# Whole experts of one batch between the stages of the other batch's chain

## The chip, the cores and the metric

One NeuronCore of a Trainium2 chip runs the whole program. The metric is the device time in microseconds of one execution, the median of several runs.

## The reference

Four transformer layers over x of 2 batches x 1024 tokens x 256 features, with a context of 77 tokens per batch. All of it is f32:

```
x += tanh(g) * attention0(LN(x), ctx);  x += tanh(g) * experts0(LN(x))   # 8 experts + 1 shared, 256->1024->256, erf gelu, top 2
x += tanh(g) * attention1(ctx, LN(x));  x += tanh(g) * linear1(LN(x))    # keys from ctx and tokens; 8 linear experts, top 2
x += tanh(g) * cosine2(LN(x), ctx);     x += tanh(g) * (mlp2 + peer2)    # gated MLP; product keys: 1024 tiny experts, top 8 of 64x64
x += tanh(g) * attention3(LN(x), ctx);  x += tanh(g) * experts3(LN(x))   # 8 experts, 256->1024->256, top 2
```

## The kernel before, in words

X stays in SBUF, as do its normalised and transposed columns (XT, split in a high and a low part). A batch has 8 tiles of 128 tokens, in two chunks of four tiles. Most products are three matmuls on split operands (`product`, L1064 to L1068); the down projections of the experts marked plain (layer 0 of batch 1 and layer 3 of batch 0) are f32 matmuls instead (L1481).

The order of all work is written by `timeline()`. It puts phases of jobs into numbered slots, with a rank in each slot, and each engine (TensorE, VectorE, ScalarE, GpSimd, and SP for the loads) goes through that one list in order and runs its part of each phase. A wait in an engine's queue holds all that the list has behind it on that engine.

The slots of the kernel before are these:

- Batch 0: tokens and attention of layer 0 (slots 2 to 21), routers (to 30), then the 9 experts of layer 0 at 16 slots each (31 to 175). Attention of layer 0 for batch 1 stands among them.
- `middle(0)` from slot 175 to 291: keys of layer 1 (`keys1`, `query1`), pairs of heads (`pair1`, `out1`, 187 to 204), tokens and router, linear experts (214 to 246), cosine attention of layer 2 (249 to 263), gated part (`mlp`, 267 to 291). Nothing of the other batch stands here. This is called the chain below.
- From slot 291: the 9 experts of layer 0 for batch 1 (`experts(0, 1)`, to 435), beside `product_keys(0)`: 8 tiles of `peer`, a tile each 14 slots, 17 phases each, then attention of layer 3 for batch 0, its tokens and routers (410 to 438).
- `middle(1)` from 442 to 560, then the 8 experts of layer 3 for batch 0 (560 to 688) beside `product_keys(1)`, with 13 slots per tile, and attention of layer 3 for batch 1 (672 to 692).
- The 8 experts of layer 3 for batch 1 from slot 706, alone.

An expert has 8 steps for each of two chunks. A step is an up projection (phase f), the gelu on ScalarE (L1801), and two slots later the down projection (phase 16 + f) into two accumulator banks, `acc`. The last one's sums are added to X by VectorE (L2263); only then may the next chunk's down projection begin. The up projections use the two banks of `up_ring`. The pairs of layer 1 and the cosine attention write all four of these banks.

A `peer` tile: query and scores on TensorE (phases 0 to 2), copy of the scores to SIM (L1831), selection and dense weights on VectorE in phases 3 to 13 (L2302 to L2404), in the last of these also the products with the weights `pd`; then the weighting (phase 14, L2408), transposes (15), the product with `pu` (16, L1566) and the addition to X (L2412). The scores of the next tile may be copied to SIM when the dense weights of this one are done (`at["scratch"]`).

ScalarE holds one table of functions at a time. Going from one function to another of another table shows as ACT_TABLE_LOAD.

## Time and profile before

| | us |
|---|---|
| median of 3 runs | 3224.45 |
| lowest, highest | 3221.0, 3229.43 |
| the profiled execution | 3224.73 |
| its span, first to last instruction | 3222.9 |
| PE, DVE, ACT busy | 2839.8, 1948.1, 1320.2 |
| mean granted clock of PE | 0.928 |

PE is TensorE, PEld its weight loads, DVE is VectorE, ACT ScalarE, POOL GpSimd, SP the queue for loads. PEclk is the clock that the throttle granted, as a share of 2.4 GHz. In the table by stretches each engine has its busy time and the number of its instructions in brackets. A busy PE is not PE at its peak: matmuls are pipelined, their starts stand closer than their durations. Idle before an instruction stands in brackets with the instruction that ended it.

### The profile page before, as it was taken

Reading aid. Unit: us, or ns where it says so; the run is one execution under the profiler, and the core shown is the slowest. Engines: PE = TensorE matmul, PEld = TensorE weight load, DVE = VectorE, ACT = ScalarE, POOL = GpSimd, SP = SyncE. Lnnn points to the kernel's source line nnn. Section 1 sums busy time; section 2 is a strip of 40 time slices with the busy share of each in tenths; the row PEclk is TensorE's granted clock in tenths of the full one; section 3 lists DMA queues with packets and bytes.
Section 4 is the critical chain, followed back from the end, with each engine's and each line's share of the span. In section 5 each row is a group of like instructions: output and inputs, shape, how many; then the busy total and the mean of one; then the engine's idle time right before and its main releaser. Section 6 shows DMA issues by size and latency. Waiting matters only on the chain.

```text
span 3222.9 us, 44670 instructions
## 1 busy us (share of the span) xinstructions
PE 2839.8 (88%) x16824; PEld 2384.8 (74%) x16824; DVE 1948.1 (60%) x4541; ACT 1320.2 (41%) x2166; POOL 186.7 (6%) x234
## 2 busy tenths in 40 slices
PE   5899999787886899999997787867999999989999
PEld 4789898565665788888885556656878887779998
DVE  5555544577665577867545775664778785434443
ACT  2466555444032333333443451323433334435554
POOL 1000000110022000000001100120000001000000
PEclk9799999898797999999997897979999999979999
DMA  2011111000000111001110000011001111101111
GB/s 84 14 39 34 46 51 60 1 1 17 14 31 27 53 40 40 27 27 40 40 45 0 1 1 30 4 40 66 27 27 34 40 40 33 38 21 41 46 53 40
DMA packets 33807, 105.87 MB, mean 33 GB/s; under 512 B 4220, under 2 KB 8931, under 8 KB 33213
## 3 DMA queue, kind: packets, MB, share of 16 engines
q1 hardware_dynamic: 33597, 103.02, 9.3%
q8 instruction: 138, 2.26, 0.3%
q14 instruction: 72, 0.59, 0.1%
HBM read 100.91 MB, written 2.10 MB: 32 GB/s over the span
## 4 chain that ended last, share of the span: by engine, by line
PE 66%; DVE 25%; issue 4%; ACT 3%; POOL 1%; DMA 0%; SPq 0%; DVEq 0%; POOLq 0%; ACTq 0%
PE wide L1066 10%; PE wide L1067 10%; PE wide L1068 10%; PE wide L1481 8%; PE bank L1081 5%; PE bank L1066 5%; PE bank L1068 4%; PE bank L1067 4%; PE wide L1378 2%; DVE tiny L2148 2%; DVE P L2392 2%; DVE MASK L2393 2%; PE bank L1566 2%; DVE MASK L2399 1%; DVE P L2401 1%
## 5 line engine op out<-in xcount | busy, mean ns | idle before, releaser
L1801 ACT ACTIVATE H_raw<-wide,cols 128x512 f32<-128x512 f32 x544 | 373.7, 688 | 810.6 <-PE wide L1068 809.9
L1481 PE MATMUL wide<-W_raw,H_raw 128*128 128x256 f32 x2176 | 525.1, 385 | 23.8 <-DVE X L2263 23.0
L1481 PEld LDWEIGHTS wide<-W_raw,H_raw 128*128 128x128 f32 x2176 | 415.5, 192 | 92.5 <-issue 28.6
L1066 PE MATMUL wide<-XT_hi,W_hi 128*128 128x512 f32 x1088 | 478.2, 440 | 6.3 <-DVE W_lo L1998 2.8
L1067 PE MATMUL wide<-XT_lo,W_hi 128*128 128x512 f32 x1088 | 431.2, 396 | 0.0
L1068 PE MATMUL wide<-XT_hi,W_lo 128*128 128x512 f32 x1088 | 428.8, 394 | 0.0
L2256 DVE TENSOR_TENSOR H_lo<-H_raw,H_hi 128x512 fp32r<-128x512 f32 x272 | 187.8, 691 | 265.5 <-ACT H_hi L1804 264.0
L1066 PE MATMUL wide<-W_hi,H_hi 128*128 128x256 f32 x1088 | 309.3, 284 | 1.2 <-DVE X L2263 1.1
L1068 PE MATMUL wide<-W_hi,H_lo 128*128 128x256 f32 x1088 | 308.7, 284 | 0.0
L1067 PE MATMUL wide<-W_lo,H_hi 128*128 128x256 f32 x1088 | 308.7, 284 | 0.0
L1068 PEld LDWEIGHTS wide<-XT_hi,W_lo 128*128 128x128 f32 x1088 | 206.6, 190 | 47.7
L1066 PEld LDWEIGHTS wide<-XT_hi,W_hi 128*128 128x128 f32 x1088 | 208.7, 192 | 43.6 <-issue 10.1
L1081 PE MATMUL bank<-ident,P 128*128 128x128 f32 (+1 forms) x784 | 130.2, 313 | 115.0 <-DVE P L1869 98.3
L1067 PEld LDWEIGHTS wide<-XT_lo,W_hi 128*128 128x128 f32 x1088 | 208.6, 192 | 30.2
L1066 PEld LDWEIGHTS wide<-W_hi,H_hi 128*128 128x128 f32 x1088 | 208.7, 192 | 13.6 <-issue 2.0
L1998 DVE TENSOR_TENSOR W_lo<-W_raw,W_hi 128x1024 fp32r<-128x1024 f32 x102 | 125.3, 1229 | 154.1 <-ACT W_hi L1628 153.7
L1067 PEld LDWEIGHTS wide<-W_lo,H_hi 128*128 128x128 f32 x1088 | 208.7, 192 | 9.6
L1068 PEld LDWEIGHTS wide<-W_hi,H_lo 128*128 128x128 f32 x1088 | 208.6, 192 | 0.0
L1081 PEld LDWEIGHTS bank<-ident,P 128*128 128x128 f32 (+1 forms) x784 | 104.4, 164 | 140.3 <-DVE P L1869 106.0
L1804 ACT ACTIVATE H_hi<-H_raw 128x512 fp32r<-128x512 f32 x272 | 172.0, 632 | 8.6
L1066 PE MATMUL bank<-V_hi,XT_hi 128*128 128x512 f32 (+1 forms) x384 | 155.8, 406 | 13.3 <-DVE V_lo L1998 5.5
L2423 POOL TENSOR_TENSOR rs<-rs,half 128x4 f32<-128x4 f32 (+2 forms) x57 | 54.5, 956 | 1831.9 <-DVE rs L1864 1831.9
(287 smaller groups left out, 5102.2 us busy)
## 6 DMA issues: line engine op xcount, KB each, us to landing
W_raw<-in_blocks SPq DMA_DIRECT2D x136, 512.0 KB, 3.5
V_raw<-in_blocks SPq DMA_DIRECT2D x37, 512.0 KB, 4.4
X<-in_x SPq DMA_DIRECT2D x4, 512.0 KB, 6.8
V_whole<-in_up_embed SPq DMA_DIRECT2D x2, 1024.0 KB, 5.6
out<-X SPq DMA_DIRECT2D x4, 512.0 KB, 2.9
P<-in_ctxw SPq DMA_DIRECT2D x5, 256.0 KB, 4.1
rows<-in_rows SPq DMA_DIRECT2D x1, 1024.0 KB, 5.2
P<-in_ctxw SPq DMA_DIRECT2D x5, 128.0 KB, 4.8
```

The costliest lines, as they stand in the source:

```text
L1066: e.matmul(out, lh, rh, start=first, stop=False, skip_group_check=True)
L1067: e.matmul(out, lh, rl, start=False, stop=False, skip_group_check=True)
L1068: return e.matmul(out, ll, rh, start=False, stop=last, skip_group_check=True)
L1081: return e.transpose(out, in_, ident[0:n, 0:n])
L1378: m = e.matmul(wide[r][:, n * BANK:(n + 1) * BANK], j.q.qT.it[64 * r:64 * r + 64, c * P:(c + 1) * P], KT1[64 * r:64 * r + 64, c, n * 512:( ...
L1481: m = e.matmul(out, raw[:, i * P:(i + 1) * P], j.wd[f // 4].hold.it[2][:, f % 4 * D:(f % 4 + 1) * D], start=f == 0 and i % 2 == 0, stop=f ...
L1566: m = e.matmul(j.po.it[:, 0:D], j.ST.it[:, i * P:(i + 1) * P], j.wu.hold.it[3][:, i * D:(i + 1) * D], start=i == 0, stop=i == 7)
L1801: e.activation(raw[:, :], j.ups[p].it[:, :], ACT.Gelu, bias=bias).then_inc(j.gelu[p][0], 1)
L1804: e.activation(hh[:, :], raw[:, :], ACT.Copy).then_inc(j.hi[p][0], 1)
L1998: e.tensor_tensor(lo[:, :], raw[:, :], hi[:, :].bitcast(F32), ALU.subtract).then_inc(j.lo[0], 1)
L2148: e.tensor_reduce(tn[:, o:o + 1], wide[r][:, :], X_AXIS, ALU.max).then_inc(*steps.next())
L2256: e.tensor_tensor(hl[:, :], raw[:, :], hh[:, :].bitcast(F32), ALU.subtract).then_inc(j.lo[p - 8][0], 1)
```

## The change

- `expert` places one expert; `experts(layer, b, at, first, last, pace)` places a range of them.
- `middle` takes whole experts of the other batch: `seam` of them between the keys and the pairs, `beside` beside the tokens, router and linear experts, `late` beside the gated part. All three are 1, in both middles. The product-key stretch keeps 6 experts of layer 0 (batch 1) and 5 of layer 3 (batch 0), at a pace of 1.4 slots per step.
- `attend` places the attention with its tokens and router by halves of a batch (chunks) and gives back the slot `ready`, at which the first half's tokens are done. The experts of layer 0 (batch 0) and of layer 3 (batch 1) begin there.
- The last three phases of a `peer` tile go behind the start of the next tile, and the copy to SIM waits for the shifted scores of the tile before.
- The router's transposed weights take a buffer of another ring. `kn_words` is the same buffer under another name, `summing` an assertion.

```diff
-    def experts(layer, b, at, pace=1):
+    def expert(layer, b, e, at, pace=1.0):
 
         n = EXPERTS + (1 if layer == 0 else 0)
+        plain = (layer, b) in ((0, 1), (3, 0))
 
         def slot(step):
-            return at + int(step * pace)
...
-        plain = (layer, b) in ((0, 1), (3, 0))
-
-        for e in range(n):
-            for j, name in enumerate((f"f{layer}u_{2 * e}", f"f{layer}d_{2 * e}", f"f{layer}u_{2 * e + 1}",
-                                      f"f{layer}d_{2 * e + 1}")):
-                job = Job("weight", 3, name=name, big=True, plain=plain and name[2] == "d")
-                need = 16 * e + 2 * j
-                put(slot(need - 4), 2, job, 0)
-                put(slot(need - 2), 2, job, 1)
-                put(slot(need - 2), 2, job, 2)
-            for k, c in enumerate(chunks_of(b)):
...
-                step = 16 * e + 8 * k
-                job = Job("expert", 24, layer=layer, b=b, item=e, c=c, final=e == n - 1, plain=plain)
-                for f in range(8):
-                    put(slot(step + f), 0 if slot(step + f) % 2 == 0 else 2, job, f)
-                    put(slot(step + f + 1), 0, job, 8 + f)
-                    put(slot(step + f + 2), 3, job, 16 + f)
-        return slot(16 * n)
+            return at + int(step * pace + 4) - 4
+
+        for j, name in enumerate((f"f{layer}u_{2 * e}", f"f{layer}d_{2 * e}", f"f{layer}u_{2 * e + 1}",
+                                  f"f{layer}d_{2 * e + 1}")):
+            job = Job("weight", 3, name=name, big=True, plain=plain and name[2] == "d")
+            need = 2 * j
+            put(slot(need) - 4, 2, job, 0)
+            put(slot(need) - 2, 2, job, 1)
+            put(slot(need) - 2, 2, job, 2)
+        for k, c in enumerate(chunks_of(b)):
+            step = 8 * k
+            job = Job("expert", 24, layer=layer, b=b, item=e, c=c, final=e == n - 1, plain=plain)
+            for f in range(8):
+                put(slot(step + f), 0 if (step + f) % 2 == 0 else 2, job, f)
+                put(slot(step + f + 1), 0, job, 8 + f)
+                put(slot(step + f + 2), 3, job, 16 + f)
+        return slot(16)
+
+    def experts(layer, b, at, first, last, pace=1.0):
+
+        for e in range(first, last):
+            expert(layer, b, e, at + int((e - first) * 16 * pace), pace)
+        return at + int((last - first) * 16 * pace)
...
-    def attention(layer, b, at, pace):
-        end = at
-        for i in range(TPB):
-            n = {0: 7, 2: 11, 3: 7}[layer]
-            end = max(end, small(Job("attention", n, layer=layer, tile=b * TPB + i, b=b), at + int(i * pace)))
-        return end
+    def attend(layer, b, at, pace):
+
+
+        n = {0: 7, 3: 7}[layer]
+        ready, end = None, at
+        for i, c in enumerate(chunks_of(b)):
+            for k, t in enumerate(tiles_of(c)):
+                done = small(Job("attention", n, layer=layer, tile=t, b=b), at + int((i * CT + k) * pace))
+            s = tokens(2 * layer + 1, c, max(done, end - 2))
+            ready = s if ready is None else ready
+            end = small(Job("router", 4, layer=layer, key=2 * layer + 1, c=c), s)
+        return ready, end
...
-    s = attention(0, 0, max(s, 8), 1)
-    s = route(0, 0, s)
-    f0 = s
-    f1 = experts(0, 0, f0)
+    f0, s = attend(0, 0, max(s, 8), 1)
+    f1 = experts(0, 0, f0, 0, EXPERTS + 1)
     for i, c in enumerate(chunks_of(1)):
-        tokens(0, c, f0 + 8 + 4 * i, ("ln1g", "ln1b"), True)
-    s = attention(0, 1, f0 + 24, 3)
-    route(0, 1, s + 4)
-    def middle(b, at):
-
-        weights("a1", at - 10, at - 6)
...
+    def middle(b, at, layer, first, seam, beside, late, ask=0):
+
+
+
+        if b == 0:
+            weights("a1", at - 10, at - 6)
+            weights("a1k", at - 10, at - 6)
...
@@ -219,7 +229,10 @@
                 e = small(Job("keys1", 3, tile=t, b=b), s + k)
             if i == 0:
                 for k in range(2):
-                    small(Job("query1", 4, tile=tiles[k], b=b), s + 4 + k)
+                    small(Job("query1", 4, tile=tiles[k], b=b), max(s + 4, ask) + k)
+        e = max(e, ask + 5)
+        if seam:
+            e = max(e, experts(layer, 1 - b, at, first, first + seam) + 2)
         for i, t in enumerate(tiles):
             at0 = e + 2 * i
             if i > 1:
...
         for i in range(4):
             for c in chunks_of(b):
                 s = small(Job("linear", 4, key=3, item=i, c=c, final=i == 3), s)
+        if beside:
+            pace = (s + 2 - end) / (16 * beside + 3)
+            experts(layer, 1 - b, end - 1, first + seam, first + seam + beside, pace)
...
-        s = e
+        free, s = s + TPB + 7, e
         for i in range(MLP_PARTS):
             for name in [f"m2u_{i}"] + ([f"m2d_{i // 2}"] if i % 2 == 0 else []):
                 weights(name, s - 6, s - 2)
             for c in chunks_of(b):
                 s = small(Job("mlp", 3, item=i, c=c, key=5), s)
+        if late:
+            experts(layer, 1 - b, free, first + seam + beside, first + seam + beside + late, (s - free) / (16 * late + 3))
         return s
 
...
         for i in range(TPB):
-            e = small(Job("peer", 17, tile=b * TPB + i, key=5, final=i == TPB - 1), s + pace * i)
-        s = e
-        weights("a3q", s - 2, s + 1)
-        weights("a3o", s - 2, s + 1)
+            job = Job("peer", 17, tile=b * TPB + i, key=5, final=i == TPB - 1)
+            for p in range(17):
+                late = p if p < 14 or job.final else 2 * p - 11
+                put(s + pace * i + ((2 * p - 2 if i else p) if p < 3 else late), 1 if p < 14 else 1.5, job, p)
+            e = s + pace * i + 17
+        weights("a3q", e - 8, e - 3)
+        if b == 0:
+            weights("a1k", e - 2, e + 2)
+        weights("a3o", e - 1, e + 3)
+        if b == 0:
+            weights("a1", e, e + 4)
+        return e
+
+    def last_attention(b, at, pace):
         for i, c in enumerate(chunks_of(b)):
-            e = tokens(6, c, s + i)
-        s = attention(3, b, e, 2)
-        return route(3, b, s)
-
-    s = middle(0, f1)
-    f2 = experts(0, 1, s)
+            e = tokens(6, c, at + i)
+        return attend(3, b, e, pace)
+
+    s = middle(0, f1, 0, 0, 1, 1, 1)
+    f2 = experts(0, 1, s, 1 + 1 + 1, EXPERTS + 1, 1.4)
     s = product_keys(0, s, 14)
-    s = middle(1, max(s, f2) + 4)
-    f3 = experts(3, 0, s)
+    _, s = last_attention(0, s, 2)
+    s = middle(1, max(s, f2) + 4, 3, 0, 1, 1, 1)
+    f3 = experts(3, 0, s, 1 + 1 + 1, EXPERTS, 1.4)
     s = product_keys(1, s, 13)
-    f4 = experts(3, 1, max(f3, s + 4))
+    ready, _ = last_attention(1, s, 2)
+    f4 = experts(3, 1, max(f3, ready), 0, EXPERTS)
     for c in chunks_of(0):
         small(Job("store", 1, c=c), f3 + 4)
...
-                j.ps2, j.turned, j.rwT, j.rwT_at = small_banks.take(), raised("router_turned"), qT_ring.take(), raised("rwT_copied")
+                j.ps2, j.turned, j.rwT, j.rwT_at = small_banks.take(), raised("router_turned"), pT_ring.take(), raised("rwT_copied")
...
             if f == 0:
-                j.acc_free = list(acc_free)
+                assert at["summing"] is None, "the accumulators are another job's"
+                at["summing"], j.acc_free = j, list(acc_free)
...
+                at["summing"] = None
...
-                j.scratch = at["scratch"] + at["keys1_region"]
+                j.scratch = at["sim"] if j.tile % TPB else at["scratch"] + at["keys1_region"]
...
+                at["sim"] = [j.shifted]
...
-                    m = turn(j.ps2.it[:, i * P:i * P + parts], j.kn.it[0:parts, i * P:(i + 1) * P])
+                    m = turn(j.ps2.it[:, i * P:i * P + parts], j.kn_words[0:parts, i * P:(i + 1) * P])
```

## Rows read from the trace of the kernel before

**Rows 1.** The page: busy time by engine, and the granted clock in 40 slices.
```profile
PE 2839.8 (88%) x16824; PEld 2384.8 (74%) x16824; DVE 1948.1 (60%) x4541; ACT 1320.2 (41%) x2166; POOL 186.7 (6%) x234
...
PEclk9799999898797999999997897979999999979999
```

**Rows 2.** Busy time by stretches; columns as in the first line.
```profile
core 0: us, PE busy (x) PEld busy (x) DVE busy (x) ACT busy (x) POOL busy (x), PEclk, DMA share, GB/s
50.00:115.00 65.00, 45.86 (x232) 38.64 (x232) 32.06 (x131) 15.07 (x42) 2.02 (x2) 0.64 0.00 1
570.00:650.00 80.00, 58.63 (x334) 43.58 (x336) 48.51 (x142) 34.05 (x82) 15.22 (x15) 0.83 0.00 1
785.00:830.00 45.00, 27.67 (x97) 22.22 (x98) 24.19 (x95) 6.22 (x11) 3.40 (x3) 0.53 0.08 30
830.00:880.00 50.00, 45.42 (x191) 35.50 (x189) 35.49 (x81) 1.86 (x5) 0.55 (x1) 0.98 0.07 22
985.00:1095.00 110.00, 82.18 (x403) 70.42 (x404) 53.41 (x86) 30.84 (x44) 8.53 (x9) 0.87 0.13 47
1102.00:1548.00 446.00, 430.64 (x1972) 364.56 (x1971) 344.41 (x799) 165.02 (x227) 0.00 (x0) 0.98 0.11 36
1700.00:1745.00 45.00, 30.95 (x119) 21.21 (x118) 23.78 (x76) 12.36 (x27) 6.04 (x6) 0.67 0.00 1
1745.00:1810.00 65.00, 42.99 (x244) 30.29 (x246) 41.36 (x124) 26.31 (x66) 11.82 (x12) 0.79 0.00 1
2145.00:2250.00 105.00, 76.78 (x398) 65.86 (x398) 52.31 (x85) 31.29 (x44) 8.55 (x9) 0.91 0.12 42
2259.00:2687.00 428.00, 407.49 (x1871) 343.20 (x1870) 341.06 (x794) 159.78 (x218) 0.00 (x0) 0.99 0.10 33
2825.00:2870.00 45.00, 37.21 (x154) 30.57 (x154) 16.88 (x49) 14.80 (x22) 1.01 (x1) 0.61 0.00 1
```

**Rows 3.** The timeline of PE: one plain step; start, duration, form, count.
```profile
1102.25 0.58 PE L1066 MATMUL wide<-XT_hi,W_hi 128*128 128x512 f32 x1
...
1103.81 1.89 PE L1481 MATMUL wide<-W_raw,H_raw 128*128 128x256 f32 x8
1105.35 0.58 PE L1066 MATMUL wide<-XT_hi,W_hi 128*128 128x512 f32 x1
```

**Rows 4.** PE's groups in 1102:1548: count, busy, mean ns, idle before.
```profile
L1481 PE MATMUL wide<-W_raw,H_raw 128*128 128x256 f32 x891 | 216.0, 386 | 11.9 <-DVE X L2263 11.9
```

**Rows 5.** The timeline of DVE, tile 3 of the product keys.
```profile
1267.51 1.11 DVE L2302 MAX8 V<-SIM 128x8 f32<-128x64 f32 x8 [1.04 <-ACT SIM L1831]
...
1276.16 1.23 DVE L1998 TENSOR_TENSOR W_lo<-W_raw,W_hi 128x1024 fp32r<-128x1024 f32 x1 [2.76 <-ACT W_hi L1628]
...
1311.96 1.23 DVE L2408 TENSOR_TENSOR P<-P,P 128x1024 f32<-128x1024 f32 x1
1315.73 1.68 DVE L2263 SCALAR_TENSOR_TENSOR X<-wide,RW,X 128x256 f32<-128x256 f32 x4 [2.54 <-PE wide L1481]
1319.99 0.48 DVE L2412 SCALAR_TENSOR_TENSOR X<-bank,tg,X 128x256 f32<-128x256 f32 x1 [2.58 <-PE bank L1566]
1321.51 0.61 DVE L2302 MAX8 V<-SIM 128x8 f32<-128x64 f32 x4 [1.04 <-ACT SIM L1831]
```

**Rows 6.** Line L2412, the last addition of a tile: what it waited for.
```profile
  PE bank L1566: 119.1, 16
```

**Rows 7.** The timeline of ACT: a table load between a copy and a gelu.
```profile
1312.04 1.28 ACT L1801 ACT_TABLE_LOAD   x1
1313.33 1.27 ACT L1801 ACTIVATE H_raw<-wide,cols 128x512 f32<-128x512 f32 x2
```

**Rows 8.** ACT's groups in 985:1095, and the longest wait of PE there (total, times, longest).
```profile
L1813 ACT ACT_TABLE_LOAD x1 | 1.3, 1283 | 0.0
L1801 ACT ACT_TABLE_LOAD x1 | 1.3, 1283 | 0.0
...
PE bank L1081 <- DVE P L1869: 10.3, 1, 10.3
```

More of the change, by code:

```diff
@@ L200, in timeline @@
         s = tokens(0, c, 2 + 2 * i, ("ln1g", "ln1b"), True)
-    s = attention(0, 0, max(s, 8), 1)
-    s = route(0, 0, s)
-    f0 = s
-    f1 = experts(0, 0, f0)
+    f0, s = attend(0, 0, max(s, 8), 1)
+    f1 = experts(0, 0, f0, 0, EXPERTS + 1)
     for i, c in enumerate(chunks_of(1)):
-        tokens(0, c, f0 + 8 + 4 * i, ("ln1g", "ln1b"), True)
-    s = attention(0, 1, f0 + 24, 3)
-    route(0, 1, s + 4)
-    def middle(b, at):
-        weights("a1", at - 10, at - 6)
-        weights("a1k", at - 10, at - 6)
+        tokens(0, c, f0 + 16 + 4 * i, ("ln1g", "ln1b"), True)
+    attend(0, 1, f0 + 32, 3)
+    def middle(b, at, layer, first, seam, beside, late, ask=0):
+        if b == 0:
+            weights("a1", at - 10, at - 6)
+            weights("a1k", at - 10, at - 6)
         ctx1 = small(Job("context1", 4, b=b), at - 8)
@@ L247, in middle @@
             job = Job("cosine", 10, layer=2, tile=t, b=b)
-            for p, (late, rank) in enumerate(((0, 0.4), (1, 0.5), (2, 0.2), (3, 0.1), (3, 0.3), (4, 0.6), (5, 0.05), (5, 0.55),
+            for p, (later, rank) in enumerate(((0, 0.4), (1, 0.5), (2, 0.2), (3, 0.1), (3, 0.3), (4, 0.6), (5, 0.05), (5, 0.55),
                                               (6, 0.8), (7, 0.75))):
-                put(s + i + late, rank, job, p)
+                put(s + i + later, rank, job, p)
             if i % CT == CT - 1:
@@ L426, in build_program @@
         rw_free = [[] for _ in range(CHUNKS)]
-        W, at = {}, {"keys1_region": [], "keys23": [], "scratch": [], "router": [], "ones": []}
+        W, at = {}, {"keys1_region": [], "keys23": [], "scratch": [], "router": [], "ones": [], "summing": None}
         def plan_load(j, p):
@@ L498, in plan_key_tail @@
                 j.kn, j.tn = qs_ring.take(), tn_ring.take()
+                j.kn_words = j.kn.it
                 j.ps.until(j.squared)
@@ L803, in plan_pair1 @@
             if p == 0:
+                assert at["summing"] is None
                 j.q, j.k1 = at["q1", j.tile], at["k1_at"]
@@ L1583, in key_values @@
                 wait_free(j.kn)
-                e.activation(j.kn.it[0:parts, 0:D], j.ps.it[0:parts, 0:D], ACT.Copy).then_inc(j.raw[0], 1)
-                e.activation(j.kn.it[0:parts, D:2 * D], j.ps.it[0:parts, 0:D], ACT.Square).then_inc(j.squared[0], 1)
+                e.activation(j.kn_words[0:parts, 0:D], j.ps.it[0:parts, 0:D], ACT.Copy).then_inc(j.raw[0], 1)
+                e.activation(j.kn_words[0:parts, D:2 * D], j.ps.it[0:parts, 0:D], ACT.Square).then_inc(j.squared[0], 1)
             def key_columns(j, parts, key0):
@@ L1958, in vector @@
                     if q == 0:
-                        head_sums(j, j.kn.it, parts, j.tn.it)
+                        head_sums(j, j.kn_words, parts, j.tn.it)
                     elif q == 1:
-                        head_norms(j, j.kn.it, parts, j.tn.it)
+                        head_norms(j, j.kn_words, parts, j.tn.it)
                 elif kind == "context2":
```

## The prediction

> **What bounds the kernel now.** I read the page first [rows 1]: TensorE is busy 88% of the span, VectorE 60%, and the granted clock falls in two places of the pattern, once for each batch. So TensorE is the bound in most stretches and waits in some. The table by stretches [rows 2] says which. For each row I take the full-speed work as clock x PE busy, and the room as the stretch minus that. Where product keys run beside experts (1102:1548 and 2259:2687) PE is busy 431 of 446 us and 407 of 428: little room, and VectorE is busy 344 and 341 there. In the chain of one batch alone there is room: 80 - 0.83 x 58.6 = 31 us around the keys (570:650), 45 - 0.53 x 27.7 = 30 us in the router (785:830), 50 - 0.98 x 45.4 = 5.5 us in the linear experts, and 110 - 0.87 x 82.2 = 38.5 us in the gated part (985:1095): 105 us. The second batch has 24 (1700:1745) and 31 (1745:1810), the router and linear stretches as in the first, and 105 - 0.91 x 76.8 = 35 (2145:2250). In these stretches the clock row is 0.5 to 0.9, so TensorE spends part of them at 1.2 of 2.4 GHz, always after stretches in which it was partly idle.
>
> **The price of an expert.** A plain expert (up projection split, down projection in f32) has 16 steps. One step between two neighbours runs from 1102.25 to 1105.35, 3.10 us [rows 3]; an expert is 49.6 us of PE, three are 149 us per batch. That work is neither added nor removed. It leaves the product-key stretch and enters the chain, so the sum is: what the first gets shorter, minus what the second gets longer.
>
> **Product keys, first batch.** In 446 us for 8 tiles (55.75 each), 891 matmuls of the down projection ran [rows 4], 8 per step: 111.4 steps, 13.9 per tile, 43.2 us. PE busy per tile is 53.8, so a tile's own PE work is 10.6 us. With a pace of 1.4 a tile of 14 slots holds 10 steps: 31.0 + 10.6 = 41.6 us of PE. VectorE becomes the floor. The tile from 1267.51 to the end of the weighting at 1313.19 is nearly solid [rows 5]: 45.7 us, minus 2.8 of idle, minus the experts' part in it (two weight splits, one round of additions: 2 x 1.2 + 1.6 = 4.0) is 38.9, and 0.5 for the last addition: 39.4. The experts' VectorE work is 2 x 1.2 + 2 x 1.7 = 5.8 us per expert, 3.6 for 10 steps. Floor 43.0 us. What now stands between two tiles, 1313.19 to 1321.51, is idle but for 2.2 us (weighted product, transposes, up projection, next scores, one after the other; idle before the last addition 119 us in 16 tiles [rows 6]). The edit puts phases 14 to 16 into slots 17, 19, 21 behind the next tile's start, and lets the next scores be copied when the shifted scores are done, so this chain goes beside the next tile. I take 45 us per tile; bounds 43 (nothing lost) and 52 (VectorE and PE wait for each other in turn, as the accumulators are handed on once in 8 steps: PE waits 11.9 us for L2263 here [rows 4]). Term: 8 x 45 - 446 = -86 us.
>
> **Product keys, second batch.** 428 us, 53.5 per tile; 13 / 1.4 = 9.3 steps per tile, VectorE 42.8, PE 39.4; I take 44.5. Term -72 us.
>
> **What follows the product keys.** First batch: of 144 steps 111.4 lie in the tiles and about 2 ahead, 30.6 cover the attention of layer 3 (1548 to 1745). After it, 96 steps, of which 80 + 2 lie there: 14 remain. 16.6 x 3.10 = -51 us. But cover is gone: by slots, the experts ended 3 before the next chain began (435, 438); now they end at 134 past the start of the product keys and the attention, its tokens and routers at 147. Some 10 to 13 slots at 3 us lie open, of which PE fills half: +20 (0 to 40). Second batch: 128 - 104 - 2 = 22 steps before, 80 - 74 - 2 = 4 after: -56 us. The first four tiles of attention (slots 112 to 125) stand alone, but the last experts start at 128, after half the tokens, and cover the other half, where before the routers stood alone (45 - 0.61 x 37.2 = 22 us of room in 2825:2870 [rows 2]). +10 (0 to 40). Terms -31 and -46.
>
> **The start.** Experts begin at slot 21 and not 31. The room in 50:115 is 65 - 0.64 x 45.9 = 36 us, but PE still waits in its own order for the two routers. -20 (0 to -35).
>
> **The chain, first batch.** Three whole experts come in, +149, less what they fill. *Keys seam*: the 16 steps stand in slots 165 to 181, the pairs start 2 slots after. They fill only gaps that lie behind them in the order: the second half of the keys and two queries. 14 of the 31 us. *Router and linear part*: pace 42 + 2 slots over 19, 2.3 slots a step. The linear part has 5.5 us of room, so it grows by nearly each step in it; the tokens and routers get 4 or 5 steps, 14 us of 30. 18 of 36 us together. *Gated part*: 10.3 us of the room are one wait for tokens [rows 8], the other 28 make 3.5 us for each of its 8 jobs. A job stands in 3 slots and gets 2.1 steps, 6.5 us, for that gap; the first steps lie in the wait for the tokens. 24 of 38.5. Sum 56, bounds 25 and 85. Term +93. Second batch: the keys seam has 55 us of room instead of 31, I take 25: +82.
>
> **Tables.** In the gated part Gelu and Silu alternate. A load of the other table takes 1.28 us and the next Gelu starts 0.01 us after its end [rows 7]; in 985:1095 there are two [rows 8]. Up to four per job, 32 x 1.28 = 41 us of ScalarE per batch. ScalarE is busy 30.8 of 110 us [rows 2]; with 16 Gelus (11 us) and the loads it is 83 in some 134. I count them as cover, with 1.5 us per job on PE's path (12 us, inside the 24 of fill). The Trainium skill (ScalarE: Activation LUTs, What ACT_TABLE_LOAD costs) gives about 2.66 us for a switch, a drain of 1.38 us beside the load. An estimate from it puts ScalarE at 127 of 134 us, where it could bind; the row shows no such drain.
>
> **Small parts.** The weights of layer 1 are loaded once per batch as before; the router's transposed weights go to a ring of three buffers instead of two; the views `kn_words` and the `summing` assertions issue nothing. The loads move with their experts in SP's queue; the DMA share is 0.22 at most in all stretches [rows 2]. I cost this at nothing; a block that comes late costs a few us at the first step of one expert.
>
> **Sum.** -86 - 72 - 31 - 46 - 20 + 93 + 82 = -80 us. The profiled run took 3224.7 us for a span of 3222.9, and the median is 3224.45, so I subtract from the median: 3144 us.
>
> **Rivals.**
> *A, fuller seams.* The fill is 85 us per batch and the tiles sit on their floor (43.2, 43.0). 2 x 85 - 123 = 47 more, and 26 more from the tiles: 3071 us. For it speaks that the clock recovers in the seams; against, that PE's queue is in order. 0.15.
> *B, seams that don't fill.* PE waits in its queue at a router's or token's instruction, and the step behind it can't run. Fill 25 per batch: +73, 3217 us (3195 to 3232). 0.12.
> *C, slower than before: the tiles stay long.* PE and VectorE pass the accumulators, splits and weighted products to and fro in one written order; with fewer steps per slot each waits for the other. At 52 and 50.5 us per tile the tiles give 54 us instead of 158: 3248 us. The other terms sum to +78, so it decides from 4.9 us less gain per tile on: a mean of 49.7 us per tile is the break-even. Against it: VectorE's chain within a tile is solid now. 0.12.
> *D, tables on the path.* Each of 32 loads per batch stands between a Silu and the down projection: 41 - 12 = 29 us more per batch, 3202 us. 0.06. The Trainium skill's drain (the same section) would by an estimate add up to 32 x 1.38 = 44 us per batch to this rival, 3290 us; the row has nothing of it.
> The forecast, 3100 to 3190, has 0.55.
>
> **Range and chances.** 3055 to 3232 takes in A, B and D and leaves out most of C and the far end of A. 0.3% of this kernel (10 us) is about what a measurement can tell from no change: faster, below 3215, 0.55 + 0.15 + 0.06 and a part of B, 0.79; same 0.08; slower 0.13.
>
> **What would show it.** Product-key tiles start every 44 to 46 us instead of 54 to 56, with VectorE busy over 90% there; if 50 or more, C. The stretch from the last expert of layer 0 to the first product-key tile (about 535 us now) grows to about 630, with the clock at 0.9 or more in the router and the gated part; if it grows by 125 or more, B. Steps of layer 3's attention stand open after the experts' end. The first expert's up projection starts some 30 us earlier. What makes me wrong most easily is the fill, which I read from gaps and not from a run with the steps in them.

## The result and the profile after

| | before | after |
|---|---|---|
| median, us | 3224.68 | 3209.04 |
| lowest, highest | 3218.95, 3229.43 | 3200.46, 3214.26 |
| profiled execution, span | 3224.73, 3222.9 | 3213.79, 3211.9 |
| mean granted clock | 0.928 | 0.931 |

The ratio is 0.9946, with a 95% interval of 0.9935 to 0.9957: 16 us less, where I had forecast 80 less. The page of the changed kernel, its busy times and its clock row (as [rows 1]):

```profile
span 3211.9 us, 44692 instructions
...
PE 2840.2 (88%) x16824; PEld 2386.8 (74%) x16824; DVE 1942.5 (60%) x4541; ACT 1364.1 (42%) x2200; POOL 190.5 (6%) x234
...
PEclk9899999989898999999997998888999989999999
```

The busy shares are those of before, but for one point more on ScalarE. Of the 40 digits of the clock one is a 7 and nine are an 8, where seven were a 7 and three an 8: most of the deep places are filled, and shallow ones take their place. The table by stretches (as [rows 2]; stretches are chosen to hold the same work):

```profile
core 0: us, PE busy (x) PEld busy (x) DVE busy (x) ACT busy (x) POOL busy (x), PEclk, DMA share, GB/s
50.00:115.00 65.00, 57.31 (x323) 50.67 (x321) 37.76 (x137) 25.30 (x59) 2.06 (x2) 0.79 0.00 1
575.00:660.00 85.00, 77.51 (x390) 64.81 (x390) 36.75 (x108) 33.52 (x70) 14.24 (x13) 0.97 0.11 38
818.00:868.00 50.00, 37.31 (x155) 29.99 (x154) 26.59 (x98) 13.90 (x20) 3.40 (x3) 0.73 0.13 48
868.00:950.00 82.00, 79.81 (x351) 64.91 (x349) 35.88 (x79) 9.43 (x16) 0.55 (x1) 1.00 0.05 14
1052.00:1195.00 143.00, 124.69 (x637) 105.59 (x636) 64.67 (x111) 75.61 (x89) 12.73 (x16) 0.99 0.10 38
1202.70:1591.40 388.70, 340.55 (x1534) 286.40 (x1533) 333.21 (x779) 143.76 (x195) 0.00 (x0) 0.94 0.09 30
2370.20:2740.00 369.80, 324.62 (x1459) 273.09 (x1458) 331.09 (x775) 132.64 (x183) 0.00 (x0) 0.93 0.08 28
```

The chain is denser, as intended. The product-key stretches are 389 and 370 us long instead of 446 and 428. PE is busy only 88% there now (97 and 95% before), VectorE 86 and 90%, and neither is full.

The table below sets the terms of the prediction beside what the two traces give. Its borders are the VectorE instructions that end a stage (additions to X, first MAX8 of a stretch), in us from the start of the span.

| stretch | before | after | change | forecast |
|---|---|---|---|---|
| start to end of layer 0's experts, batch 0 | 0 to 586 | 0 to 589 | +3 | -20 |
| chain, batch 0, to the first product-key tile | 586 to 1102 | 589 to 1203 | +97 | +93 |
| product keys, batch 0 | 446 | 389 | -57 | -86 |
| after them, and the keys of batch 1 | 1548 to 1943 | 1591 to 1986 | 0 | -31 + 25 |
| router and linear part, batch 1 | 92 | 134 | +42 | +32 |
| cosine attention and gated part, batch 1, to the tiles | 224 | 250 | +26 | +25 |
| product keys, batch 1 | 428 | 370 | -58 | -72 |
| from there to the end | 532 | 468 | -64 | -46 |

The measured column sums to -11, as the spans do. Its first row is the loosest: in the twelve kernels whose start is the same code (this one and eleven of the experiments below), this border lies anywhere from 582 to 592 us.

### The profile page after: what moved, and what is told of

Same layout as the page of the kernel before. It is cut to its first block and busy times, and to the rows that moved or that the text cites. A ratio compares the mean times of both kernels' runs of the same rounds, so it can differ in the third digit from the quotient of the medians.

```text
span 3211.9 us, 44692 instructions
## 1 busy us (share of the span) xinstructions
PE 2840.2 (88%) x16824; PEld 2386.8 (74%) x16824; DVE 1942.5 (60%) x4541; ACT 1364.1 (42%) x2200; POOL 190.5 (6%) x234
## 5 line engine op out<-in xcount | busy, mean ns | idle before, releaser
L1515 PE MATMUL wide<-W_raw,H_raw 128*128 128x256 f32 x2176 | 531.0, 388 | 34.8 <-DVE X L2297 34.8
L1100 PE MATMUL wide<-XT_hi,W_hi 128*128 128x512 f32 x1088 | 471.6, 433 | 58.1 <-DVE W_lo L2032 37.1
L1515 PEld LDWEIGHTS wide<-W_raw,H_raw 128*128 128x128 f32 x2176 | 419.9, 195 | 101.5 <-issue 37.2
L1101 PE MATMUL wide<-XT_lo,W_hi 128*128 128x512 f32 x1088 | 438.9, 403 | 0.0
L1102 PE MATMUL wide<-XT_hi,W_lo 128*128 128x512 f32 x1088 | 436.0, 401 | 0.0
```

What stands on the lines that cost most here:

```text
L1100: e.matmul(out, lh, rh, start=first, stop=False, skip_group_check=True)
L1101: e.matmul(out, lh, rl, start=False, stop=False, skip_group_check=True)
L1102: return e.matmul(out, ll, rh, start=False, stop=last, skip_group_check=True)
L1515: m = e.matmul(out, raw[:, i * P:(i + 1) * P], j.wd[f // 4].hold.it[2][:, f % 4 * D:(f % 4 + 1) * D], start=f == 0 and i % 2 == 0, stop=f ...
```

## What a tile waits for now

PE in the changed kernel, first tile of the product keys; start, duration, form, count, and in brackets the idle time before:

```profile
1225.94 1.89 PE L1515 MATMUL wide<-W_raw,H_raw 128*128 128x256 f32 x8
...
1229.04 0.60 PE L1115 MATMUL bank<-ident,QS 128*128 128x128 f32 x4
1238.69 3.68 PE L1515 MATMUL wide<-W_raw,H_raw 128*128 128x256 f32 x8 [9.05 <-DVE X L2297]
1241.88 0.72 PE L1100 MATMUL wide<-XT_hi,W_hi 128*128 128x512 f32 x1
...
1243.60 1.89 PE L1515 MATMUL wide<-W_raw,H_raw 128*128 128x256 f32 x8
```

VectorE in the same place:

```profile
1224.19 1.22 DVE L2426 TENSOR_TENSOR P<-EXB 128x1024 f32<-128x1024 f32 x1
...
1236.41 1.22 DVE L2435 TENSOR_TENSOR P<-P,MASK 128x1024 f32<-128x1024 f32 x1
1237.67 1.66 DVE L2297 SCALAR_TENSOR_TENSOR X<-wide,RW,X 128x256 f32<-128x256 f32 x4
1239.24 1.21 DVE L2426 TENSOR_TENSOR P<-EXB 128x1024 f32<-128x1024 f32 x1
```

This is the longest of PE's waits here. The expert's sums (L2297 here, L2263 before) stand in VectorE's order behind a row of dense-weight instructions of 1.22 us each. PE needs the accumulators back for its next down projection (L1515), waits 9.05 us, and then runs eight matmuls in 3.68 us that take 1.89 elsewhere: about the ratio of the two levels, 1.2 and 2.4 GHz. VectorE, which made PE wait, later waits for PE and ScalarE in its turn. PE's waits in 1202.7 to 1537.7, seven tiles (line waited for, total, times, longest; `issue` is a wait whose end the profile ties to nothing):

```profile
PE wide L1515 <- DVE X L2297: 16.5, 3, 9.1
PE wide L1100 <- issue: 12.0, 5, 6.2
PE wide L1100 <- DVE W_lo L2032: 9.8, 3, 6.9
```

and those of VectorE:

```profile
DVE V L2336 <- ACT SIM L1865: 26.4, 5, 9.2
DVE P L2442 <- ACT P L1874: 11.4, 5, 4.7
```

In the kernel before PE waited 15 us in eight tiles, 11.9 of them for these additions [rows 4]; now it stands still for 39 in seven: 16.5 for the additions, 9.8 for the low part of split weights, 12.0 for what the profile doesn't show. Its down projections in the first stretch of tiles:

```profile
L1515 PE MATMUL wide<-W_raw,H_raw 128*128 128x256 f32 x640 | 157.0, 390 | 16.5 <-DVE X L2297 16.5
```

and what the last additions of the tiles (L2446, as [rows 6]) waited for:

```profile
  PE bank L1600: 19.2, 7
```

640 are 80 steps, 10 per tile, as forecast; and the chain at the end of a tile no longer holds VectorE (19 us instead of 119 in 16 tiles).

## The experiments

Each is the changed kernel with the edit shown, if nothing else is said. `middle`'s last three numbers are the experts in the keys seam, beside the router and linear part, and in the gated part.

**The order of the product keys.** Alone in the kernel before (e5), and undone in the changed kernel (e4):

```diff
-                put(s + pace * i + ((2 * p - 2 if i else p) if p < 3 else late), 1 if p < 14 else 1.5, job, p)
+                put(s + pace * i + p, 1, job, p)
...
-                j.scratch = at["sim"] if j.tile % TPB else at["scratch"] + at["keys1_region"]
+                j.scratch = at["scratch"] + at["keys1_region"]
```

> The kernel before with one part of the change alone: the new order of the peer phases and the earlier copy to SIM. Without the experts' move, with the halves, the order gave tiles of 54.4 and 50.4 us for 55.75 and 53.5. Theory 1 (PE was nearly full in these tiles, so the order alone fills only its small gaps; the rest of the 60 us of the run without moves comes from the halves at the end and the start): 3228 - 15 to - 30, so 3198 to 3213 us. Theory 2 (the order is the whole gain): 3170 us.

> The changed kernel with the old order of the peer phases and the old wait of the copy to SIM. Theory 1 (the new order carries the shorter tiles: the serial 12 us between two tiles stand open again, over a VectorE chain of 43): tiles of 52 to 54 us instead of 47.9 and 45.2, 3290 us. Theory 2 (the tiles are short because fewer steps stand in them, PE and VectorE wait for each other anyway): tiles of 48 to 50, 3209 to 3240 us.

Measured: e5 3203.26 us, ratio 0.9922 (0.9902 to 0.9941), 25 us less. e4 3287.31, ratio 1.018 (1.0153 to 1.0206). Both came as theory 1 had it. The order alone gives 25 us, and the moves without it are a loss: with 10 steps in a tile and the old order, tiles start 53.8 and 52.1 us apart, with the new one 47.9 and 45.2.

**The three moved experts.** None moved (e2), and the one beside the router and linear part left where it was (e3):

```diff
-    s = middle(0, f1, 0, 0, 1, 1, 1)
-    f2 = experts(0, 1, s, 1 + 1 + 1, EXPERTS + 1, 1.4)
+    s = middle(0, f1, 0, 0, 0, 0, 0)              # e3: 1, 0, 1
+    f2 = experts(0, 1, s, 0, EXPERTS + 1, 1.0)    # e3: 2, EXPERTS + 1, 1.2
```

and so for `middle(1, ...)` and `f3`.

> The changed kernel without the move of experts: none in the seams, all 9 and 8 beside the product keys at pace 1. The halves and the new order of the peer phases stay. Theory 1 (the move is worth nothing: what the seams fill, some 100 us in both batches, the thinner product-key stretches lose again, 6 us per tile of 16 and the open attention): 3195 to 3215 us, no slower than the changed kernel. Theory 2 (the move carries the gain, the rest is neutral): 3225 us or more.

> The changed kernel without the expert beside the router and linear part in both batches; 7 and 6 experts beside the product keys at pace 1.2. That expert adds 39 and 42 us to the chain of its 49.6, so it fills only 10.6 and 7.6. Theory 1 (it is worth more beside the product keys, where PE has 6 us per tile free): 3209 - 10 to - 25. Theory 2 (the product-key stretch pays full price for it as well): 3209 + 5 to + 20.

Measured: e2 3167.76, ratio 0.9816 (0.9798 to 0.9835); e3 3163.0, ratio 0.9798 (0.9782 to 0.9814), some 20 us faster than even its theory 1 had it. **Without the moves the kernel is 42 us faster than with them** (0.9946 - 0.9816 of 3227). e2 went beyond both theories: I had not thought that the moves could cost that much. Its first seven tiles (columns as in the table by stretches, here and below):

```profile
1094.20:1474.80 380.60, 368.94 (x1706) 313.05 (x1705) 299.66 (x697) 142.20 (x196) 0.00 (x0) 0.99 0.10 35
```

PE is at 97% and a clock of 0.99: it is the bound. By the prediction's prices its work is 14 x 3.10 + 10.6 = 54.0 us per tile, and the tiles start 54.4 apart. By stretches, from e2 to after: chain of batch 0 512 to 613 (+101), its tiles 444 to 389 (-55), what follows them with the keys of batch 1 0, router and linear part of batch 1 +42, its gated part +26, its tiles 411 to 370 (-41), end -33, start +7 (no edit lies there; it is within the spread named above). The 48 moved steps of a batch, 149 us of PE, take 101 us in the first chain, and the tiles give back 55. From e3 to after (46 us by the medians) the third expert adds 39 and 42 in the chain; the tiles, with the pace going from 1.2 to 1.4 as well, shorten by only 6 (395 to 389) and 6 (376 to 370), and what follows them by 8 and 5.

So the whole change is the sum of two larger ones: e2, which has everything but the moves, is 60 us faster than the kernel before, and the moves take 42 back. Of the 60, 25 are the order of the product keys (e5), and 31 lie after the last product-key tile (532 us in e5, 501 in e2), where the experts of layer 3 begin by halves.

**Is VectorE the floor of a tile?** Four of its 1.22 us instructions per tile are left out (heads 1 and 2 of the dense weights lack their part), in the changed kernel (e9) and in e2 (e10):

```diff
-                        else:
+                        elif h == 3:
```

> The changed kernel with four of VectorE's 1.22 us instructions left out of each peer tile (the product and sum of heads 1 and 2 of the dense weights, so these heads are missing in the output): 4.9 us less VectorE work per tile, PE's work unchanged. Theory 1 (with 10 or 9.3 steps per tile VectorE is the floor, PE's waits are its slack): tiles of 47.9 and 45.2 fall by 4 to 5 us each, 3209 - 65 to - 80, about 3137 us. Theory 2 (the wait is of the order, not of VectorE's amount of work): tiles fall by less than 2 us, 3180 to 3209 us.

> The same four instructions left out in the run without moves (14 and 13 steps per tile; the same heads are missing in the output). Theory 1 (PE is the floor there): tiles of 54.4 and 50.4 fall by at most 2 us, 3168 - 0 to - 30 us, so the cut is worth less than half of what it is worth with the moves. Theory 2 (VectorE's chain sets both): as much as with the moves, 3168 - 70.

Measured: e9 3127.19, ratio 0.9686 (0.967 to 0.9703); e10 3138.2, ratio 0.9719 (0.9702 to 0.9735). Of the 4.9 us cut from a tile, the changed kernel wins 4.9 and 5.4 from tile to tile (47.9 and 45.2 to 43.0 and 39.8), e2 only 2.2 and 1.5 (54.4 and 50.4 to 52.2 and 48.9). As a whole that is 84 us with the moves, more than the 65 to 80 of theory 1, and 31 without. Seven tiles of e9, then of e10:

```profile
1193.40:1494.70 301.30, 285.76 (x1323) 241.63 (x1322) 254.46 (x649) 121.14 (x166) 0.00 (x0) 0.98 0.10 30
```

```profile
1100.50:1466.10 365.60, 364.50 (x1706) 310.88 (x1705) 265.51 (x669) 142.28 (x196) 0.00 (x0) 1.00 0.11 37
```

With the moves a tile goes by VectorE, one for one, though VectorE is busy only 86% of it; without them mainly by PE, with under half of the cut won. That fits the third expert's 6 us in eight tiles: PE's work was no longer what they lasted.

**Can the order get the tiles to 45 us?** The next tile's query earlier (e6: `2 * p - 5` for `2 * p - 2` in the line shown above), and the weights' loads and splits one slot earlier where the pace is over 1.2 (e7).

```diff
-            put(slot(need) - 4, 2, job, 0)
-            put(slot(need) - 2, 2, job, 1)
-            put(slot(need) - 2, 2, job, 2)
+            put(slot(need) - (4 if pace <= 1.2 else 5), 2, job, 0)
+            put(slot(need) - (2 if pace <= 1.2 else 3), 2, job, 1)
+            put(slot(need) - (2 if pace <= 1.2 else 3), 2, job, 2)
```

> The changed kernel with the next tile's query and scores three slots earlier (slots 9, 11, 13 of the tile ahead instead of 12, 14, 16). In the changed kernel VectorE waits 26.4 us in five tiles for the copy to SIM, which stands behind the steps that PE holds back. Theory 1 (each engine waits for the other through the one written order; give the scores more lead and VectorE is solid, 43 to 44 us per tile): 3209 - 20 to - 45 us. Theory 2 (the wait only moves to the splits and the accumulators, which PE waits for): 3209 within 8 us.

> The changed kernel with the weight splits of the experts at pace 1.4 and wider one slot earlier, their loads too. PE waits 37.1 us for the split W_lo in nine places, up to 9.7 us, and 34.8 for the additions to X; in the run without moves it waits for neither. Theory 1 (the split stands too late in VectorE's list, behind 4.9 us phases, and its clock falls after each wait): 3209 - 15 to - 30. Theory 2 (VectorE is the floor of the tiles, PE's wait is only its slack): 3209 within 8 us.

Measured: e6 3210.71, ratio 0.9943 (0.9924 to 0.9961), as theory 2 had it. e7 3219.74, ratio 0.9967 (0.9949 to 0.9984), slower than both of its theories. (What its expectation says of the run without moves is off: there PE waits 13.8 us for the additions and 5.7 for the splits.) In e7 PE's waits for the splits fall from 37.1 us to 15.5, those for the additions to X rise from 34.8 to 39.8 and those for the weighted product from 9.5 to 20.2: a part of what is taken away comes up in the next places of the one written order. The tiles do get shorter, though. They start 46.9 and 43.9 us apart, 1 less than in after, and the two stretches are 383 and 361 us, 15 less together. What makes e7 slower lies elsewhere: the condition on the pace takes in the moved experts too (their pace is 44 / 19 = 2.3 beside router and linear part, and over 1.2 in the gated part), and from the end of the linear experts to the first tile e7 takes 263 us in either batch, where after takes 253 and 250. The earlier splits beside the product keys alone were not run.

**Fewer experts, wider pace.** One expert moved, into the gated part, with a pace of 1.05 and 1.0 (e8) or 1.2 and 1.15 (e11), the latter so that the experts end with layer 3's attention and not before it. Two moved with 1.3 and 1.33 (e12). Only the one in the keys seam, 1.05 and 1.0 (e15).

```diff
-    s = middle(0, f1, 0, 0, 1, 1, 1)
-    f2 = experts(0, 1, s, 1 + 1 + 1, EXPERTS + 1, 1.4)
+    s = middle(0, f1, 0, 0, 0, 0, 1)              # e12: 1, 0, 1    e15: 1, 0, 0
+    f2 = experts(0, 1, s, 1, EXPERTS + 1, 1.2)    # e8: 1.05    e12: 2, ..., 1.3    e15: 1, ..., 1.05
```

> The run without moves with one expert put back beside the gated part of each batch, 8 and 7 experts beside the product keys at pace 1.05 and 1.0. In the changed kernel this expert costs the chain 28 us of its 49.6. Theory 1 (the tiles give back the full 49 us as long as PE and not VectorE bounds them: 50.4 and 54.4 us now, floor 43): 3168 - 2 x 20 = 3128 us. Theory 2 (the product-key stretch shrinks by no more than the chain grows): 3160 to 3175 us.

> One expert beside each gated part, none in the other seams; the 8 and 7 experts beside the product keys stand at pace 1.2 and 1.15 instead of 1.05 and 1.0, so that they reach past the attention of layer 3 (slot 154 for 147, and 129 for 128). Theory 1 (a tile wants some 12 steps, and the attention wants cover to its end): tiles of 49 to 50, no open attention, 3171 - 15 to - 30 us. Theory 2 (what the tiles lose, the longer tail takes back): 3165 to 3175 us.

> The run without the middle expert (one in the keys seam, one beside the gated part), with the 7 and 6 that are left at pace 1.3 and 1.33 instead of 1.2, so that they cover the attention of layer 3 to its end. Theory 1 (cover of the attention is what was missing): 3163 - 10 to - 20 us. Theory 2 (at 10.7 and 9.8 steps per tile VectorE is the floor, and the tiles stay at 48 while more steps are left over for the tail): 3163 + 5 to + 25 us.

> Only the expert in the keys seam is moved (none beside router and linear experts, none in the gated part), product keys at pace 1.05 and 1.0; the new order of the product keys and the start by halves stay. Against the kernel with no expert moved (3168 us). Theory 1 (the keys seam grows by 30 us and the product keys' stretch shortens by less, as each tile keeps waiting between PE and VectorE): 3168 to 3180 us, ratio 0.982 to 0.985. Theory 2 (all of a step's 3.1 us that leaves a tile is won, as the tiles are PE's at this pace): 3135 to 3155 us, ratio 0.971 to 0.977.

| | us | ratio, interval |
|---|---|---|
| e8 gated part, 1.05 and 1.0 | 3170.92 | 0.9825 (0.9806 to 0.9843) |
| e11 gated part, 1.2 and 1.15 | 3146.21 | 0.9738 (0.9722 to 0.9754) |
| e12 keys seam and gated part, 1.3 and 1.33 | 3156.21 | 0.977 (0.9754 to 0.9787) |
| e15 keys seam alone | 3172.15 | 0.9828 (0.9799 to 0.9857) |

e8 came out as its theory 2 had it, e11 and e15 as their theory 1 had it; e12 lies between its two theories.

Against e2 (0.9816) a single moved expert changes nothing that can be told at the narrow pace, in either place. With one moved, the wider pace is worth 28 us. Seven tiles of e11, with one expert moved, and of e3, with two, both at pace 1.2:

```profile
1128.20:1468.20 340.00, 322.21 (x1482) 271.35 (x1481) 293.38 (x687) 128.43 (x177) 0.00 (x0) 0.98 0.10 33
1162.60:1502.80 340.20, 322.25 (x1482) 271.56 (x1481) 293.53 (x687) 128.40 (x177) 0.00 (x0) 0.98 0.10 33
```

They take 340 us in both, where after takes 335 with three moved, and PE waits 18 us there instead of 39, at a clock of 0.98 instead of 0.94. A tile's length goes by the pace and not by how many experts were moved. The next table sets the tiles of batch 0 (mean from start to start) beside the two sums at the prediction's prices, for n steps in a tile: 3.10 n + 10.6 for PE, 39.4 + 0.36 n for VectorE. The sums are estimates.

| pace | run (experts moved) | steps | PE's sum | VectorE's sum | measured | above the larger |
|---|---|---|---|---|---|---|
| 1.0 | e2 (0) | 14.0 | 54.0 | 44.4 | 54.4 | 0.4 |
| 1.05 | e8, e15 (1) | 13.3 | 51.9 | 44.2 | 53.1 | 1.2 |
| 1.2 | e11 (1), e3 (2) | 11.7 | 46.8 | 43.6 | 48.6 | 1.8 |
| 1.3 | e12 (2) | 10.8 | 44.0 | 43.3 | 46.7 | 2.7 |
| 1.4 | after (3) | 10.0 | 41.6 | 43.0 | 47.9 | 4.9 |

The nearer the two sums come, the more is lost between the engines, and past a pace of 1.3 the tiles of batch 0 don't get shorter. (Batch 1, in the same way: -0.5 at pace 1.0, 0.7 at 1.15, 1.6 at 1.2, 3.2 at 1.33, 2.4 at 1.4.) Whether a wider pace with nothing moved would do as well as e11 was not run, so how much of e11's lead over e2 belongs to the moved expert isn't shown.

**The start.** Layer 0's attention of batch 1 at its old slots (e1); at wider ones, in e11 (e14: `attend(0, 1, f0 + 60, 6)`); the whole start old (e13).

```diff
-    f0, s = attend(0, 0, max(s, 8), 1)
+    s = attention(0, 0, max(s, 8), 1)
+    s = route(0, 0, s)
+    f0 = s
...
-        tokens(0, c, f0 + 16 + 4 * i, ("ln1g", "ln1b"), True)
-    attend(0, 1, f0 + 32, 3)
+        tokens(0, c, f0 + 8 + 4 * i, ("ln1g", "ln1b"), True)
+    s = attention(0, 1, f0 + 24, 3)
+    route(0, 1, s + 4)
```

(This is e13. e1 keeps the first `attend` line and has `f0 + 18` and `f0 + 34` for `f0 + 8` and `f0 + 24`.)

> The changed kernel with one thing put back: the attention of layer 0 for batch 1 stands at its old slots (55 on, routers together at the end), not by halves with a router in the middle. In the changed kernel the first expert ends 18 us earlier than before, and this lead is gone by 344 us: PE waits 4.2 us for XT_lo at a router at 270 and 1.1 at 327, and the clock falls behind each. Theory 1 (the router in the middle spends the lead): the lead of 14 to 18 us stays, 3209 - 15 = 3194 us. Theory 2 (the early experts only shift the same work, PE was full anyway): the lead is gone elsewhere, 3209 us.

> One expert moved (the one in the gated part, pace 1.2 and 1.15 beside the product keys, as in the run with 3146 us), and the attention of batch 1 in layer 0 is spread wider (from slot f0 + 60 with a pace of 6 instead of f0 + 32 with 3), so that its router isn't asked for before its VectorE work is done. Theory 1 (the lead is lost by the PE gap of 4 us at that router and the 12 to 16 us at the lower clock around it): 3128 to 3140 us, ratio 0.968 to 0.972. Theory 2 (the lead is lost because VectorE and the experts' steps are shared there wherever the attention stands): 3141 to 3151 us, ratio 0.972 to 0.976.

> The changed kernel with only its start undone: the first experts begin after the routers and the attention of layer 0 as in the kernel before (slot 31, not 21), the rest stays. Theory 1 (the lead of 18 us at the first expert is lost again by 344 us, so the start is worth nothing): 3205 to 3217 us, ratio 0.993 to 0.997. Theory 2 (the lead does arrive at the end, and the +3 read from the milestones is an accident of where it is measured): 3222 to 3234 us, ratio 1.000 to 1.003.

Measured: e1 3205.53, ratio 0.9927 (0.9906 to 0.9947), between its theories and too near to 0.9946 to tell; e14 3148.76, ratio 0.9759 (0.9743 to 0.9775), against 0.9738 for e11; e13 3224.81, ratio 0.9991 (0.9981 to 1.0); both as their theory 2 had it. My theory up to e14 was that the 18 us by which the first half-expert ends earlier are lost again at 270 to 344 us, at a wait of 4 us for the second router's tokens. e13 fells it: undoing the start costs 14.5 us. What it shows besides is that with the old start, the eighth half-expert (the expectations count it as the ninth part) ends at 355 us, where the kernel before, with the same slots there, is at 347, and the last of the layer at 600 instead of 587. Something else in the change costs some 8 to 13 us there. PE's longest waits in 311 to 355 of e13, and the stretch itself:

```profile
PE bank L1124 <- DVE RW L2285: 3.2, 2, 2.7
```

```profile
311.00:355.00 44.00, 39.16 (x235) 33.86 (x235) 24.61 (x90) 16.02 (x26) 1.38 (x1) 0.92 0.11 37
```

Of the edits left there I took the rank of the up projection within its slot, which goes by the step's number now and by the slot's before. With layer 0 beginning at an odd slot (31, and 21 in the changed kernel) these are opposite. Three runs set it back for layer 0 of batch 0 alone, with the old start (e16), in the changed kernel (e17), and in e11 (e18):

```diff
-                put(slot(step + f), 0 if (step + f) % 2 == 0 else 2, job, f)
+                put(slot(step + f), 0 if (slot(step + f) if (layer, b) == (0, 0) else step + f) % 2 == 0 else 2, job, f)
```

> The changed kernel with its start undone (3225 us in the run before this), and one thing more: in the experts of layer 0, batch 0, the up projection's place within its slot goes again by the slot's number (as in the kernel before) and not by the step's number, which swaps it against the steps of the routers. Seen so far: with the old start and the new places the ninth part of an expert ends at 355 us, in the kernel before at 346. Theory 1 (the place within the slot makes the router's wait of 3.2 us and the stretch at the lower clock behind it): 3212 to 3220 us, ratio 0.995 to 0.998, the ninth part at 345 to 348. Theory 2 (it comes from something else): 3221 to 3229 us, ratio 0.998 to 1.001, the ninth part at 354 to 357.

> The changed kernel as it is, with only the up projection's place within its slot by the slot's number for the experts of layer 0, batch 0. Theory 1 (the lead of the start, 18 us at the first expert, was eaten by these places): 3190 to 3202 us, ratio 0.990 to 0.993, and the last expert of that layer ends near 578 instead of 589. Theory 2 (the lead is eaten by the second router's wait for its tokens, whatever the places): 3204 to 3213 us, ratio 0.994 to 0.996, end of that layer 587 to 591.

> The best version so far (one expert moved, into the gated part, pace 1.2 and 1.15 beside the product keys; 3146 us) with the same edit of the places in layer 0, batch 0. Theory 1: 3128 to 3140 us, ratio 0.969 to 0.973. Theory 2: 3142 to 3150 us, ratio 0.973 to 0.976.

Measured: e16 3210.73, ratio 0.9946 (0.9929 to 0.9963), the eighth half-expert at 349; e17 3199.56, ratio 0.9915 (0.9894 to 0.9935), the layer's end at 578; e18 3141.43, ratio 0.9733 (0.9713 to 0.9753). The same stretch in e16:

```profile
311.00:355.00 44.00, 43.96 (x291) 39.09 (x290) 30.15 (x100) 22.14 (x35) 1.38 (x1) 1.00 0.14 49
```

No wait, clock 1.00, and 291 matmuls instead of 235. In the changed kernel the stretch from 270 to 355 has a clock of 0.90, in e17 of 1.00. The ranks cost 14 us with the old start and some 10 with the new, where the intervals of 0.9946 and 0.9915 just touch. In e18 they give 5 us by the medians and 2 by the ratios, less than theory 1 expected and too little to tell from none. e18 has the lowest time of the kernels that compute the whole.

## Why the prediction was wrong

**The direction and the bound** were right: faster, 3209 lies in the range of 3055 to 3232, and the tile does go by VectorE now. The size was not: 16 us for 80. Against the table by stretches the forecast misses 69 us: 43 in the product-key tiles, 23 at the start, 17 in the router and linear parts, and 4 in the other rows taken together, less 18 that the end gave more than forecast.

**Product keys, the term that failed.** Forecast 45 and 44.5 us a tile, measured 47.9 and 45.2 from start to start, and last tiles of 54 us, which I had counted like the others although nothing overlaps their end: -115 instead of -158. The step that failed is what I put on the larger sum for the hand-overs between PE and VectorE, 2.0 us in batch 0 and 1.7 in batch 1; they took 4.9 and 2.4. That makes 25 of the 43 us, the last tiles the other 18. The floor of 43 came from VectorE's work summed up, PE's 41.6 likewise. With two engines that near to each other, in one written order, and handing accumulators to and fro, neither reaches its sum: PE waits 39 us in seven tiles and runs at a clock of 0.94 there. The prediction names this as rival C and weighs it against "VectorE's chain within a tile is solid"; that row of instructions is solid still where the rows above show it, and the expert's additions stand in the middle of it, with PE waiting for them; over seven tiles VectorE is idle 47 of 335 us, 26.4 of them for the next scores. Rival C's mechanism is what happened, at 43 of its 104 us (759 us for 16 tiles, 47.4 each; its break-even was 49.7).

**The sum's form** failed too. The -158 was booked against the moves as one thing. A part of it belongs to the order (alone, in e5, it makes the two stretches 436 and 410 us, 28 less than before), and e11 shows that the pace makes most of the rest: 395 and 381 us for the two stretches with one expert moved, 389 and 370 with three. The right question was what the second and third expert add, with VectorE near its floor; the answer lay in the prediction's own working from [rows 5] (39.4 of 43.0 us are the tile's own, and no expert moved away takes them along).

**The chain** was right for batch 0 (+97 for +93), but not by its parts: the keys seam +30 (fill of 20, forecast 14), the router and linear part +39 (11, forecast 18), the gated part +28 (22, forecast 24). In batch 1 the router and linear part grew by 42 (8 filled), the cosine and gated part by 26 (24 filled). The linear part was over-filled: in after it is at 79.8 of 82 us with a clock of 1.00, and an expert put beside router and linear part costs 40 of its 49.6 us. The clock in the router came to 0.73 and not to the 0.9 that the prediction names as a sign. (The stretch that it gives as about 535 us, from the last expert to the first tile, is 516 in the trace; the growth of 97 is what counts.)

**The start** was worth somewhat less than forecast and hidden by an edit that I left out. Forecast -20, measured -14 (e13 to after) and -10 (e16 to e17, by the ratios). The first half-expert ends 18 us earlier, not 30. The changed rank of the up projection, visible in the diff and not named in the prediction, costs 10 to 14 us in the same stretch. "Small parts" counts buffers, views and loads, and not the order inside a slot. (Its DMA share of 0.22 at most isn't in [rows 2], where the largest is 0.13; nothing hangs on it.)

**After the product keys.** The end went -64 instead of -46: the experts that start by halves give 31 of it (e5 to e2), and the rest came with the moves (501 in e2 to 468). In batch 0 what follows the tiles and the keys of batch 1 came to 0 together, for a forecast of -6, so the +20 charged there for opened cover can't be far off; no run measures it by itself.

**Rivals.** A (fuller seams, 3071) did not come. B (seams that do not fill, 3217) gives nearly the time measured and is not the reason: the fill was 52 us in batch 0's chain, 56 forecast, 25 in B. D is off: the table loads came (23 in the gated part of batch 0, for 2 in [rows 8]), but ScalarE is busy 75.6 of 143 us there, and the part grew by 28 us, where D had 26 + 29 = 55. A load in the gated part of the changed kernel, and the gelu behind it:

```profile
1076.91 1.28 ACT L1835 ACT_TABLE_LOAD   x1
1078.21 0.69 ACT L1835 ACTIVATE H_raw<-wide,cols 128x512 f32<-128x512 f32 x1
```

1.28 us, and 0.02 to the next. The drain of 1.38 us that the Trainium skill (ScalarE: Activation LUTs, What ACT_TABLE_LOAD costs) sets beside the load does not show in this gap either.

**What stays open.** How much of PE's lower clock in after is the waits' and how much the shape of the work was not separated, nor what ends the 12 us of waits marked `issue`, nor why the rank makes PE wait. That another order can't bring the tiles to 43 us isn't shown either: e6 brings nothing, but e7 takes 15 us from them and loses more in the gated parts.

## What to carry to other kernels

Before work is moved out of a stretch to relieve one engine, work out at which point the next engine binds, and price each unit of the move on its own: here one expert with a pace widened to match paid (ratio 0.9738, against 0.9816 with none), a second made it 0.977 at best, and all three 0.9946. When two engines come as near to each other in one fixed order as 41.6 and 43.0 us here, add the hand-overs to the larger sum (here 0.4 us with the sums 10 apart, 1.8 with 3 apart, 2.7 and 4.9 with 1 apart) and do not take the sum as the time. What is overlapped with the next tile stands open in the last one. And an edit of the order within a slot is an edit of every engine's queue; it wants its own term.

## What the runs showed of the hardware

A wait of PE costs more than its length: after 9.05 us of idle the next eight matmuls took 3.68 us instead of 1.89, after 5.64 us (at 1393.34 in the same trace) 3.75, and behind those, single matmuls took 0.63 us instead of 0.39 up to 1399. Seven tiles with 39 us of waits ran at a granted clock of 0.94 (after), with 18 us at 0.98 (e11). And less work for PE went with a lower clock: from e2 to after PE is busy 296 instead of 369 us in seven tiles, waits 39 instead of 12, and the clock is 0.94 instead of 0.99.
